# Splitting GpSimd's fold of q around its sums of w times v, and loading x and context from a host-made mirrored copy

### Which function is being tuned?

```python
def _autocorrelation(Q, K, V):             # 8 heads, each along L = 512
    qf = jnp.fft.fft(q, axis=2)
    kf = jnp.fft.fft(k, axis=2)
    corr = jnp.fft.ifft(qf * jnp.conj(kf), axis=2).real
    topk = int(C * np.log(L))              # 12
    w, idx = jax.lax.top_k(corr.transpose(0, 1, 3, 2), topk)
    w = jax.nn.softmax(w, axis=-1)
    ...
    for i in range(topk):
        g = jnp.minimum(idx[:, :, None, :, i] + pos, L - 1)
        out = out + w[:, :, None, :, i] * jnp.take_along_axis(v, g, axis=2)

x = x + jnp.tanh(g_xattn[0]) * _autocorrelation(_layernorm(x), ctx, ctx)
x = x + jnp.tanh(g_ffn[0]) * ffn(_layernorm(x))     # dense 2048x2048 and 8 low-rank experts
```

### What was edited?

The fold of q is cut in two: `halve_q` writes the two halvings to `qf`, `fold_q` writes `q_sym` from them. GpSimd now runs the halvings of q, the first three sums of w times v, the folds of q, and then the last three sums. The host passes x and the context a second time, with their rows in the mirrored order, and each chunk is loaded by one transfer instead of ten. The wait for `table16` moves from ahead of step 0 to the first use in step 1. ScalarE's first copy of w to float16 is made as two half-sized copies, and TensorE's first products of w take the first half before they wait for the second.

```diff
+def mirrored_rows(a):
+    n, p = np.arange(128) // 16, np.arange(128) % 16
+    after, before = 128 + (7 - n) * 16 + p, n * 16 + 15 - p
+    return a[:, np.stack([after, 256 + after, before, 256 + before], axis=1), :]
...
-                def load_mirrored(to, after, before, i, loaded):
+                def load_mirrored(to, rows, i, loaded):
                     b, c = i // NCH, (i % NCH) * C
                     sp.nop(nofuse=True)
-                    for n in range(8):
-                        sp.dma_start(to[16 * n:16 * n + 16, 0:2, :], after[b, 7 - n, :, :, ds(c, C)]).then_inc(loaded, 16)
-                    for h in range(2):
-                        sp.dma_start(to[:, 2 + h, :], before[b, :, :, h, ds(c, C)]).then_inc(loaded, 16)
+                    sp.dma_start(to, rows[b, :, :, ds(c, C)]).then_inc(loaded, 16)
...
                     for y in range(2):
                         to = (mine, other)[y]
-                        pe.wait_ge(w_hi_made, 2 * c + y + 1)
+                        if y == 1:
+                            pe.wait_ge(w_hi_made, 3 * c + 3)
                         for half in range(2):
...
-                            for row in range(2):
-                                for j in range(2):
+                            for j in range(2):
+                                if y == 0 and half == 0:
+                                    pe.wait_ge(w_hi_made, 3 * c + j + 1)
+                                for row in range(2):
                                     for h in range(2):
                                         pe.matmul(pair(to, half)[:, row, :], w_tab[:, h, 2 * half + row, j, :],
...
                 pe.wait_ge(table_loaded, 16)
-                pe.wait_ge(table16_loaded, 16)
...
                         turn_w(i - 1, other)
+                        if i == 1:
+                            pe.wait_ge(table16_loaded, 16)
                         w_spectra(i - 1, mine, other)
...
-                    for y in range(2):
-                        act.wait_ge(w_turned, 2 * c + y + 1)
-                        act.activation(wt16[:, 0, 2 * y:2 * y + 2, :], pair(four, y), ACT.Copy,
-                                       scale=UP).then_inc(w_hi_made, 1)
+                    act.wait_ge(w_turned, 2 * c + 1)
+                    for j in range(2):
+                        act.activation(wt16[:, 0, j, :], pair(four, 0)[:, j, :], ACT.Copy, scale=UP).then_inc(w_hi_made, 1)
+                    act.wait_ge(w_turned, 2 * c + 2)
+                    act.activation(wt16[:, 0, 2:4, :], pair(four, 1), ACT.Copy, scale=UP).then_inc(w_hi_made, 1)
...
-            def fold_q(eng, i):
+            def halve_q(eng, i):
                 if i >= 1:
-                    eng.wait_ge(q_made, 2 * i)
+                    eng.wait_ge(q_folded, 4 * i)
                 eng.wait_ge(x_normed, 4 * (i + 1))
                 eng.tensor_tensor(qf[:, 0:2, :], xt[:, 0:4:2, :], xt[:, 1:4:2, :], ALU.add).then_inc(q_folded, 1)
                 eng.tensor_tensor(qf[:, 2:4, :], xt[:, 0:4:2, :], xt[:, 1:4:2, :], ALU.subtract).then_inc(q_folded, 1)
+
+            def fold_q(eng, i):
+                if i >= 1:
+                    eng.wait_ge(q_made, 2 * i)
                 eng.wait_ge(q_folded, 4 * i + 2)
                 eng.tensor_tensor(q_sym[:, 0:2, :], qf[:, 0:4:2, :], qf[:, 1:4:2, :], ALU.add).then_inc(q_folded, 1)
                 eng.tensor_tensor(q_sym[:, 2:4, :], qf[:, 0:4:2, :], qf[:, 1:4:2, :], ALU.subtract).then_inc(q_folded, 1)
...
-                    for to, sign, buffer, made, own in todo if c + 1 < STEPS else todo[0:3]:
+                    for to, sign, buffer, made, own in todo[first:last]:
...
                     if i + 1 < STEPS:
+                        halve_q(pool, i + 1)
+                    if i >= 1:
+                        sum_wv(i - 1, 0, 3)
+                    if i + 1 < STEPS:
                         fold_q(pool, i + 1)
-                    if i >= 1:
-                        sum_wv(i - 1)
+                    if 1 <= i < STEPS:
+                        sum_wv(i - 1, 3, 6)
```

More of the change, by code:

```diff
@@ L110, in newton @@
                              op0=ALU.mult, op1=ALU.mult).then_inc(step, 1)
+def mirrored_rows(a):
+    n, p = np.arange(128) // 16, np.arange(128) % 16
+    after, before = 128 + (7 - n) * 16 + p, n * 16 + 15 - p
+    return a[:, np.stack([after, 256 + after, before, 256 + before], axis=1), :]
 def flamingo_kernel(nc, x, ctx_v, g_xattn, g_ffn, w_base, b_base, w_gate, w_thr, b_thr, a_w, b_w,
-                    tables, tables16, out):
+                    tables, tables16, x_rows_mirrored, v_rows_mirrored, out):
     f32, f16, bf16 = mybir.dt.float32, mybir.dt.float16, mybir.dt.bfloat16
@@ L126, in flamingo_kernel @@
     out_rows = out.rearrange("b (k p) c -> (b k) p c", p=128)
[L128 to L136, removed]
     whole = ExitStack()
@@ L277, in load_v @@
                         sp.wait_ge(v_symmed, 2 * i)
-                    load_mirrored(vt, v_after, v_before, i, v_loaded)
+                    load_mirrored(vt, v_rows_mirrored, i, v_loaded)
                 def load_v_last(i):
@@ L293, in load_x @@
                         sp.wait_ge(q_folded, 4 * (i - 1) + 2)
-                    load_mirrored(xt, x_after, x_before, i, x_loaded)
+                    load_mirrored(xt, x_rows_mirrored, i, x_loaded)
                 def store(i):
@@ L310, in load_stats @@
                         sp.wait_ge(xstat_used, n - NCH)
-                    load_mirrored(xstat, x_after, x_before, n, xstat_loaded)
+                    load_mirrored(xstat, x_rows_mirrored, n, xstat_loaded)
                 load_v(0)
@@ L528, in normalise @@
                 def normalise(i):
-                    act.wait_ge(x_loaded, 160 * (i + 1))
+                    act.wait_ge(x_loaded, 16 * (i + 1))
                     act.wait_ge(ln1_ready, i // NCH + 1)
@@ L592, in take_stats @@
                 def take_stats(n, chunk):
-                    act.wait_ge(xstat_loaded, 160 * (n - NCH + 1))
+                    act.wait_ge(xstat_loaded, 16 * (n - NCH + 1))
                     if chunk == 0:
@@ L706, in w_low @@
                     for y in range(2):
-                        dve.wait_ge(w_hi_made, 2 * c + y + 1)
+                        dve.wait_ge(w_hi_made, 3 * c + 2 + y)
                         dve.scalar_tensor_tensor(out=wt16[:, 1, 2 * y:2 * y + 2, :], in0=pair(four, y), scalar=UP,
@@ L863, in vector_attention @@
                 dve.tensor_copy(ln1_bias[:, :].rearrange("p (s h) -> p s h", s=2), turned[:, :, 1, :]).then_inc(ln1_ready, 1)
+                halve_q(dve, 0)
                 fold_q(dve, 0)
@@ L866, in vector_attention @@
                 steps(dve, step)
+            def halve_q(eng, i):
+                if i >= 1:
+                    eng.wait_ge(q_folded, 4 * i)
+                eng.wait_ge(x_normed, 4 * (i + 1))
+                eng.tensor_tensor(qf[:, 0:2, :], xt[:, 0:4:2, :], xt[:, 1:4:2, :], ALU.add).then_inc(q_folded, 1)
+                eng.tensor_tensor(qf[:, 2:4, :], xt[:, 0:4:2, :], xt[:, 1:4:2, :], ALU.subtract).then_inc(q_folded, 1)
             def fold_q(eng, i):
@@ L871, in fold_q @@
                     eng.wait_ge(q_made, 2 * i)
-                eng.wait_ge(x_normed, 4 * (i + 1))
-                eng.tensor_tensor(qf[:, 0:2, :], xt[:, 0:4:2, :], xt[:, 1:4:2, :], ALU.add).then_inc(q_folded, 1)
-                eng.tensor_tensor(qf[:, 2:4, :], xt[:, 0:4:2, :], xt[:, 1:4:2, :], ALU.subtract).then_inc(q_folded, 1)
                 eng.wait_ge(q_folded, 4 * i + 2)
@@ L880, in fold_v @@
                 def fold_v(n):
-                    pool.wait_ge(v_loaded, 160 * (n + 1))
+                    pool.wait_ge(v_loaded, 16 * (n + 1))
                     if n >= 1:
@@ L898, in sum_qk, with sum_wv @@
                         .then_inc(prod_made, 1)
-                def sum_wv(c):
+                def sum_wv(c, first, last):
                     o0r, o0i, o1r, o1i = spec_o[:, 0, 0:2, :], spec_o[:, 0, 2:4, :], spec_o[:, 1, 0:2, :], spec_o[:, 1, 2:4, :]
@@ L1414 @@
     arrays, args = {}, []
-    for name, a in [(n, inputs[n]) for n in _INS] + list(zip(("tables", "tables16"), dft_tables())):
+    for name, a in [(n, inputs[n]) for n in _INS] + list(zip(("tables", "tables16"), dft_tables())) + \
+            [("x_mirrored", mirrored_rows(inputs["x"])), ("ctx_mirrored", mirrored_rows(inputs["ctx_4096"]))]:
         a = np.ascontiguousarray(a)
```

### What did one profiled run look like?

One profiled execution on the slowest core, in us unless ns is written; L12 is line 12 of the kernel. 1 busy time (PEld: TensorE's weight loads), 2 busy tenths in 40 slices (PEclk: granted clock), 3 DMA queues, 4 the chain that ended last, 5 costly groups with the idle time before them and its releaser, 6 DMA issues.

```text
span 2977.0 us, 36063 instructions
## 1 busy us (share of the span) xinstructions
PE 2821.0 (95%) x12932; PEld 1423.0 (48%) x12932; DVE 1553.0 (52%) x2646; ACT 1088.2 (37%) x1771; POOL 1662.5 (56%) x606
## 2 busy tenths in 40 slices
PE   4899999999999999997899999999999999999999
PEld 2445455444554454554544444444444444444444
DVE  3999999999999899997421212212121211212121
ACT  3665666665666665444421211112121111112120
POOL 4788888888988888881244333342433334243430
PEclk8999999999999999998999999999999999999999
DMA  7355655555545454444655445454455545444541
GB/s 191 96 121 132 144 129 134 124 128 132 135 122 133 116 133 114 108 134 165 225 189 154 156 156 155 155 155 155 150 155 160 155 155 155 155 143 160 162 128 43
DMA packets 276396, 425.06 MB, mean 143 GB/s; under 512 B 168047, under 2 KB 168623, under 8 KB 248885
## 3 DMA queue, kind: packets, MB, share of 16 engines
q1 hardware_dynamic: 257218, 288.98, 36.7%
q10 hardware_dynamic: 19068, 134.73, 13.3%
HBM read 256.79 MB, written 134.32 MB: 131 GB/s over the span
## 4 chain that ended last, share of the span: by engine, by line
PE 48%; POOL 23%; DVE 18%; issue 6%; DMA 3%; ACT 1%; DVEq 0%; ACTq 0%; SPq 0%; POOLq 0%
PE bank L1135 41%; DVE top L772 3%; POOL spec_o L910 2%; DVE top L781 2%; POOL rows_mem L873 2%; POOL parts_mem L876 2%; POOL rows_mem L874 2%; POOL parts_mem L877 2%; DVE rows_mem L1333 2%; POOL rows_mem L884 2%; POOL v_odd L890 2%; POOL rows_mem L885 2%; DVE corr_mem L790 2%; POOL rows_mem L892 2%; POOL prods L897 1%
## 5 line engine op out<-in xcount | busy, mean ns | idle before, releaser
L1326 DVE TENSOR_TENSOR hwt_lo<-bank,hwt_hi 128x128 f16<-128x128 f32 x32 | 9.3, 292 | 1073.0 <-ACT hwt_hi L1216 1073.0
L1358 POOL TENSOR_TENSOR rows_mem<-norm,rows_mem 128x2048 f16<-128x2048 f32 x31 | 126.1, 4068 | 697.2 <-ACT rows_mem L1197 697.2
L1135 PE MATMUL bank<-w_hi,rows_mem 128*128 128x512 f16 x2048 | 489.3, 379 | 3.8 <-DVE rows_mem L1333 3.8
L1135 PE MATMUL bank<-w_hi,parts_mem 128*128 128x512 f16 x2048 | 489.1, 379 | 3.6 <-DVE rows_mem L1333 3.6
L1216 ACT ACTIVATE hwt_hi<-bank 128x128 f16<-128x128 f32 x32 | 8.9, 278 | 931.8 <-PE bank L1143 906.6
L1135 PEld LDWEIGHTS bank<-w_hi,rows_mem 128*128 128x128 f16 x2048 | 200.6, 98 | 251.3 <-DVE rows_mem L1333 13.7
L1135 PEld LDWEIGHTS bank<-w_hi,parts_mem 128*128 128x128 f16 x2048 | 200.2, 98 | 250.8 <-DVE rows_mem L1333 12.8
L910 POOL TENSOR_TENSOR spec_o<-spec_o,term 128x1024 f32<-128x1024 f32 x127 | 296.7, 2360 | 31.5 <-DVE term L726 27.1
L1135 PE MATMUL bank<-w_lo,rows_mem 128*128 128x512 f16 x1024 | 262.8, 379 | 0.0
L1135 PE MATMUL bank<-w_lo,parts_mem 128*128 128x512 f16 x1024 | 262.8, 379 | 0.0
L491 PE MATMUL bank<-spec_o,table 128*128 128x512 f32 x512 | 251.2, 614 | 9.9 <-POOL spec_o L910 5.9
(11 more groups left out here) (203 smaller groups left out, 5169.8 us busy)
## 6 DMA issues: line engine op xcount, KB each, us to landing
parts_behind<-parts_mem SPq DMA_DIRECT2D x256, 128.0 KB
parts_ahead<-parts_mem SPq DMA_DIRECT2D x128, 256.0 KB
rows_mem<-x_scratch SPq DMA_DIRECT2D x32, 1024.0 KB, 4.8
rows_mem<-parts_behind ACTq DMA_DIRECT2D x32, 1024.0 KB, 5.8
out_dram<-rows_mem SPq DMA_DIRECT2D x32, 1024.0 KB, 3.9
norm<-in_x_dram ACTq DMA_DIRECT2D x31, 1024.0 KB, 5.8
x_scratch<-norm ACTq DMA_DIRECT2D x31, 1024.0 KB, 4.9
rows_mem<-parts_ahead ACTq DMA_DIRECT2D x30, 1024.0 KB, 6.0
```

The source lines that it names most:

```text
L1135: mm = pe.matmul(dense[o][:, :], nt(par, part)[:, k, :], w[:, k, o * 512:(o + 1) * 512], start=(k == 0 and n == 0), stop=False)
L1358: pool.tensor_tensor(norm_lo, norm[:, :], norm_hi, ALU.subtract).then_inc(norm_lo_made, 1)
```

### How fast was the old version?

| | |
|---|---|
| median of 3 runs | 2975.56 us (2974.8 to 2982.65) |
| the profiled execution, its own time | 2978.79 us |
| its span | 2977.0 us |
| TensorE busy | 2821.0 us, 95% |
| VectorE busy | 1553.0 us, 52% |
| GpSimd busy | 1662.5 us, 56% |
| ScalarE busy | 1088.2 us, 37% |
| busy from 240 to 800 us (560 us): TensorE, VectorE, GpSimd, ScalarE | 535.22, 515.44, 477.45, 354.11 us |

### What did the forecast say?

With VectorE's wait for GpSimd gone, TensorE was to bind at 38.9 us a step. Terms of 51 us (steps), 5 us (split copy) and 6 us (start) sum to 62 us: 2914 us, between 2894 and 2940 us.

### Did it help?

Run time went down by 2.4%.

| | before | after |
|---|---|---|
| median of 4 runs, taken in turn | 2979.11 us (2974.8 to 2982.68) | 2908.28 us (2907.17 to 2908.95) |
| span of the profiled execution | 2977.0 us | 2907.1 us |
| TensorE, VectorE, GpSimd busy | 2821.0, 1553.0, 1662.5 us | 2815.5, 1559.7, 1661.9 us |

The ratio is 0.9762, with a 95% interval of 0.9748 to 0.9776: 70.8 us faster. The engines do the same work; what went is waiting.

A forecast was written before the change was run, and what follows sets the result against it.

The forecast's parts named there:

- The wait of VectorE's product for the first sum would vanish: Attention steps: GpSimd's first sum runs eighth instead of tenth, 4.7 us sooner, against a longest wait of 2.9 us.
- Nobody would wait for the later folds and last sums: GpSimd's list: the fold of q and last three sums end no later than the old last sum did.
- the rival in which TensorE is held 0.7 us in each step: Later folds of q or loads hold TensorE's transform of q, 20 us in all, 2995 us; slower was given 0.03.
- TensorE would bind next: Attention steps: TensorE's 38.9 us replaces 40.6 us, 1.7 us for each of about 30 steps, 51 us.
- The slow stretch behind TensorE's 2.50 us idle would go too: In the longer step, L399 to L455 took 20.95 us behind a 2.50 us idle; expected to go too.
- The split copy of w: Steps: TensorE may start some 0.3 us sooner, estimated from its eight products' 1.90 us; 5 us over all steps.
- The start: 6 us, by the late table: First correlation began at 60.66 us, held by the late table, though its products were done at 54.69 us: 6 us.

### Why was the prediction right?

The main cause of the measured 70.8 us is the order of GpSimd's list. With the two folds of q moved behind the first three sums, VectorE no longer waits for GpSimd's first sum (46.1 us in 23 of the steps before, no such wait after). That order alone, put into the kernel before, took the time from 2979.0 to 2927.41 us; the old order put back into the changed kernel cost 60.2 us.

Point by point:

- **The wait of VectorE's product for the first sum would vanish.** Right. Before, the sum ended tenth in GpSimd's list, level with or behind VectorE; after, it ended at 563.54 us, 3.1 us ahead of the product that needs it.
- **Nobody would wait for the later folds and last sums.** Right. No wait of TensorE for the fold of q and none of VectorE for a sum appears in the trace, and the step got shorter, so the rival in which TensorE is held 0.7 us in each step did not come about.
- **TensorE would bind next, and a step of 40.6 us would become 38.9 us; 51 us over 30 steps.** Right for the size: a plain step took 38.61 us, the mean of 31 steps fell from 40.82 to 38.96 us, 57.6 us together with the split copy, of 56 us forecast for both. TensorE was busy for all 39.00 us of the stretches from 529 to 607 us, and for 633.92 of the 640 us from 160 to 800 us. It binds by little, though, and not everywhere: with 8 of TensorE's products left out of each step, 1.73 us by an estimate from the trace, the plain step fell only from 38.61 to 38.06 us, where VectorE's own list bound, and in every fourth step, which has VectorE's LayerNorm work as well, VectorE's list binds even with all of TensorE's products. The forecast did not tell these steps apart.
- **The slow stretch behind TensorE's 2.50 us idle would go too.** Right. Before, behind that idle the granted clock was 0.63 from 525.5 to 530 us, most of that time at the lower of its two levels (1.2 instead of 2.4 GHz), and two products took 1.92 us (L405 at 527.89 us) that took 1.03 us a step later (567.88 us); after, the granted clock is 1.00 over the whole stretch from 160 to 800 us.
- **The split copy of w: 5 us.** The mechanism was right and the size half of what it is: with the copy back in one piece the kernel took 9.8 us more. Three of four steps were then 0.4 us longer and the fourth, where VectorE binds, was not, 0.33 us on the mean (39.29 against 38.96 us). The 0.3 us of the estimate held; 5 us are that in about half of the steps. Without the new order the copy brings no gain that shows: with the old order and all else changed, the step was 40.96 us against 40.82 us before, so the kernel's whole gain of 10.5 us there was its earlier start.
- **The start: 6 us, by the late table.** This is the term that was mis-sized: the start gained 12.3 us, because the single transfers, counted at nothing, make it by themselves. What the table held was read rightly: with ten transfers for each chunk as before and its wait moved, the start gained 7.2 us, and the first correlation waited for its products alone. But with single transfers the products were done at 48.4 instead of 54.7 us and the table was there too, so with the wait put back where it stood the kernel took the same time (2907.61 us against 2908.28 us). The prediction asked whether the single transfers lie on the path of the steady part, where they do not, and did not ask it of the start.

The chain of waits shows what the single transfers moved there. Before, it ran through the store of `last_parts` and its load back, 30.86 us (start us, us, what):

```profile
11.63 16.43 DMA last_parts<-last_split
28.75 2.11 DMA v_last<-last_parts
```

GpSimd's folds of the first chunk of the context ended hardly sooner, at 30.03 us. After, the store took 2.5 us, GpSimd began its folds at 7.21 instead of 20.54 us and ended them at 16.75 us, and the chain ran through VectorE's statistics for the LayerNorm of x, done at 27.18 us:

```profile
17.67 9.51 DVE x_stats L803 x16
```

With ten transfers and all else changed, the store took 16.9 us and the folds began at 20.49 us, as before; so the single transfers did this. Over the first 20 us the core moved 340 GB/s with them instead of 230 GB/s. Why the small store took so much longer among the ten transfers is not shown by a run.

Put in one after another, the parts are 51.6 us for the order, 9.3 us for the single transfers and the moved wait (2927.41 to 2918.08 us, the latter with the copy in one piece), and 9.8 us for the split copy; they come to 70.7 us because each is measured on top of the one before. The forecast of 62 us was short mainly at the start: 12.3 us for 6. That the steps came out at 57.6 us for 56 is in part luck, since the order alone brought the step to 39.22 us, 49.6 us for 51, and the split copy brought more than its 5 us.

The Trainium skill, in "DMA: Bandwidth & Descriptors" (section Rules for kernel authors), says to merge many small transfers into one large one. The traces agree at the start, where transfers of 64 and 256 KB became one of 1 MB and GpSimd had its first chunk at 7.21 instead of 20.54 us. They also bound the rule: in the steady part, with the same ten transfers against one, the step is 38.96 us both ways.

### What carries over to other kernels?

When one engine works through a fixed list and another waits for an item of it, count how many items stand ahead of the awaited one that nobody needs yet; moving two of them behind the awaited items was worth 51.6 us here and cost no work. Price such a move by the second loop, the one that binds when the wait is gone (here TensorE's 38.9 us), and look for a third close behind it, since it decides what the next improvement is worth; steps that carry extra work can have another engine in front (here VectorE, in every fourth). Ask of every part of a change what it does at the start as well as in the steady part: the loads were off the path in 31 steps and still moved the start.

### What did the runs show of the hardware that was not expected?

At the start, VectorE's small operations ran six to eight times longer when GpSimd was at work beside them. Before, GpSimd had nothing to do yet at that time (start us, us, ...):

```profile
9.77 0.28 DVE L674 CAST last_split<-spec_o 64x256 bf16<-64x256 f32 x1 [9.77 <-DMA spec_o<-in_tables_dram]
10.09 0.42 DVE L676 TENSOR_TENSOR spec_o<-spec_o,last_split 64x256 f32<-64x256 f32 x1
```

After, the context came earlier, and GpSimd folded it at the same time:

```profile
9.51 2.34 POOL L892 TENSOR_TENSOR rows_mem<-rows_mem 128x1024 f32<-128x1024 f32 x1
...
9.92 2.07 DVE L675 CAST last_split<-spec_o 64x256 bf16<-64x256 f32 x1 [9.92 <-DMA spec_o<-in_tables_dram]
...
11.93 2.34 POOL L897 TENSOR_TENSOR v_odd<-rows_mem 128x1024 f32<-128x1024 f32 x1
12.03 2.52 DVE L677 TENSOR_TENSOR spec_o<-spec_o,last_split 64x256 f32<-64x256 f32 x1
```

The cast took 2.07 instead of 0.28 us and the subtraction 2.52 instead of 0.42 us, and they ended 0.14 and 0.28 us behind the end of a GpSimd operation (11.85 and 14.27 us). Two operations of the same kinds that VectorE ran after GpSimd's last fold there (it ended at 16.75 us) took 0.42 and 0.28 us again. So did they in the changed kernel with ten transfers for each chunk, where GpSimd began only at 20.49 us:

```profile
8.88 0.29 DVE L688 CAST last_split<-spec_o 64x256 bf16<-64x256 f32 x1 [8.88 <-DMA spec_o<-in_tables_dram]
9.21 0.42 DVE L690 TENSOR_TENSOR spec_o<-spec_o,last_split 64x256 f32<-64x256 f32 x1
```

The store of `last_parts` was issued at 17.70 instead of 11.63 us for this, and still landed sooner, since it took 2.5 instead of 16.4 us. VectorE's products in the steps, which read one operand from PSUM, take 1.21 to 1.23 us beside GpSimd's sums and show nothing of this. The Trainium skill, in "SBUF — State Buffer" (section Who interferes with whom), says that a VectorE operation with two SBUF inputs, or one in a two-port mode such as a cast may use, shares ports with GpSimd, and that of the two engines the one that comes second is blocked until the other's operation ends. These rows agree: VectorE's operations ended 0.14 and 0.28 us behind GpSimd's, and without GpSimd beside them they took 0.28 and 0.42 us.
